# Order of masks, squares, sums, T3 of A and x transfers between the weight stages and the first pairs

### What is the reference?

```python
def reference(x, w1, w2, b2, sparse_mask, W, mask):     # x: (2, 4096, 4096) float32
    xn = (x - mean(x)) / sqrt(var(x) + 1e-5)            # over the last axis
    attn = einsum('ds,td->st', w1, w2) * sparse_mask
    y = gelu(einsum('bds,st->bdt', xn, attn) + b2)      # exact gelu
    f = einsum('bsh,oh->bso', xn, W * mask)
    return x + y + f
```

### What does the change do?

It reorders calls within the engines' lists, and moves the mask of piece 6 of W from GpSimd to VectorE. No product and no transfer is added or left out.

```diff
-POOL_MASKS = (0, 2, 4, 6)
-VECTOR_MASKS = (1, 3, 5, 7)
+POOL_MASKS = (0, 2, 4)
+VECTOR_MASKS = (1, 3, 5, 6, 7)
...
-        sum_list = ["q0", "x0", "x1", "q1", "x2", "x3", "q2", "q3", "x5", "q5", "x4", "q4"]
+        sum_list = ["q0", "x0", "x1", "q1", "x2", "x3", "q2", "q3", "q5", "x5", "q4", "x4"]
...
# TensorE, first_pair
                 run(A, place["a", 0][0], "B11", True, False, HC - 1, w_total)
-                x_sums(4)
...
-                run(B, place["a", 0][1], "B21", True, True)
+                run(B, place["a", 0][1], "B21", True, True, HC - 1, lambda: group_product(2))
...
-                run(C, place["S1", 0][0], "T1", True, False, HC - 1, lambda: group_product(2))
+                run(C, place["S1", 0][0], "T1", True, False)
...
             w_sums()
+            x_sums(4)
             first_pair()
...
# VectorE
             chain_tail(1)
+            w_mask_piece(6)
             final(("Y", 2))
             final(("Y", 3))
             w_mask_piece(7)
+            square_stat(tile_b(0))
             std_x_stat(5)
             w_combine(0)
-            square_stat(tile_b(0))
             sum_1(0)
+            square_stat(tile_a(0))
+            std_x_stat(4)
+            chain_head(2)
             w_combine(1)
-            std_x_stat(4)
+            chain_tail(2)
             sum_2(0)
-            square_stat(tile_a(0))
-            chain_head(2)
             final(("F", 0))
-            chain_tail(2)
             final(("F", 1))
...
# ScalarE
             square(tile_b(0))
+            square(tile_a(0))
             column_sums_w()
-            square(tile_a(0))
...
# GpSimd
-            x_load(tile_b(0))
             mask_load(6)
             w_load(6)
+            x_load(tile_b(0))
             w_load(7)
             mask_load(7)
...
-            mask(6)
-            combine_3(0, 4)
+            combine_3(0, 8)
             x_load(tile_b(1))
             x_load(tile_a(1))
-            combine_3(4, 8)
...
             add_gelu(("F", 3))
+            x_load(tile_b(2))
             add_prep(("C22", 0))
...
             add_snap(("C11", 0))
-            x_load(tile_b(2))
             add_prep(("C21", 0))
```

### Where does the old version spend its time?

One profiled execution on the slowest core, in us unless ns is written; L12 is line 12 of the kernel. 1 busy time (PEld: TensorE's weight loads), 2 busy tenths in 40 slices (PEclk: granted clock), 3 DMA queues, 4 the chain that ended last, 5 costly groups with the idle time before them and its releaser, 6 DMA issues.

```text
span 1144.5 us, 16175 instructions; the slowest of 8 cores (1134.3 to 1144.5 us)
## 1 busy us (share of the span) xinstructions
PE 1073.2 (94%) x5212; PEld 517.3 (45%) x5212; DVE 693.6 (61%) x592; ACT 424.9 (37%) x439; POOL 566.2 (49%) x555
## 2 busy tenths in 40 slices
PE   3789999999977799999999999999999999999997
PEld 1233444444433345444455445444555544544553
DVE  0003222224659787777777778788777877887771
ACT  0000000002334455444445555544455555544451
POOL 3111111122666666665655556665565666665663
PEclk9898999999988899999999999999999999999998
DMA  7999999999975666677767766666777666667741
GB/s 103 196 173 194 197 191 182 191 181 174 262 154 121 145 129 143 130 142 140 155 142 149 148 143 134 138 142 140 146 159 153 138 142 143 136 139 144 159 110 38
DMA packets 67618, 173.03 MB, mean 151 GB/s; under 512 B 6736, under 2 KB 24144, under 8 KB 65360
## 3 DMA queue, kind: packets, MB, share of 16 engines
q0 software_dynamic: 27920, 113.26, 56.9%
q1 hardware_dynamic: 39616, 58.74, 17.7%
HBM read 262.14 MB, written 16.78 MB: 244 GB/s over the span
## 4 chain that ended last, share of the span: by engine, by line
PE 72%; DMA 14%; POOL 4%; issue 3%; DVE 3%; ACT 1%; POOLq 0%; another core or an unknown queue 0%; SPq 0%; DVEq 0%; ACTq 0%
PE ps L443 53%; PE ps L562 14%; DMA M<-w_in 5%; DMA M<-x_in 4%; DMA AW<-W_in 3%; PE ps L594 2%; DVE S L680 2%; PE ps L424 1%; ACT M L850 1%; POOL tr L1046 1%; PE ps L406 1%; DMA out_t<-tr 1%; POOL AW L1027 1%; POOL tr L1055 1%; DMA tr<-bx_in 1%
## 5 line engine op out<-in xcount | busy, mean ns | idle before, releaser
L443 PE MATMUL ps<-AW,M 128*128 128x512 bf16 x1920 | 437.1, 383 | 7.1 <-ACT sn L892 6.4
L443 PE MATMUL ps<-TT,M 128*128 128x512 bf16 x1440 | 318.0, 380 | 5.1 <-ACT sn L892 4.7
L680 DVE TENSOR_REDUCE S<-M 128x128 f32<-128x4096 f32 x64 | 282.7, 4417 | 61.0 <-ACT M L850 47.0
L443 PEld LDWEIGHTS ps<-AW,M 128*128 128x128 bf16 x1920 | 210.4, 114 | 211.2 <-issue 36.8
L1046 POOL TENSOR_TENSOR tr<-tr,pr 128x512 f32<-128x512 f32 x128 | 174.7, 1376 | 196.2 <-ACT pr L881 160.7
L850 ACT ACTIVATE M<-M 128x4096 f32<-128x4096 bf16 x36 | 130.5, 3624 | 303.1 <-DMA M<-x_in 293.2
L443 PEld LDWEIGHTS ps<-TT,M 128*128 128x128 bf16 x1440 | 163.0, 113 | 155.0 <-issue 8.7
L562 PE MATMUL ps<-M 128*128 128x512 bf16 x832 | 182.6, 383 | 3.9 <-DMA M<-w_in 3.9
L898 ACT ACTIVATE tr<-tr 128x256 f32<-128x256 f32 (+1 forms) x124 | 52.1, 420 | 304.1 <-DVE tr L762 304.1
L614 DVE TENSOR_TENSOR AW<-ps,tr 128x512 bf16<-128x512 f32 x32 | 20.0, 683 | 205.5 <-PE ps L562 201.9
L1055 POOL TENSOR_TENSOR tr<-tr,sn 128x512 f32<-128x512 f32 x90 | 137.7, 1531 | 5.2
(11 more groups left out here) (66 smaller groups left out, 512.4 us busy)
## 6 DMA issues: line engine op xcount, KB each, us to landing
M<-x_in POOLq DMA_DIRECT2D x63, 1024.0 KB, 11.3
M<-w_in POOLq DMA_DIRECT2D x72, 512.0 KB, 21.8
tr<-bx_in SPq DMA_DIRECT2D x120, 256.0 KB, 3.7
out_t<-tr SPq DMA_DIRECT2D x120, 128.0 KB, 3.2
tr<-sm_in SPq DMA_DIRECT2D x16, 512.0 KB, 12.9
AW<-W_in POOLq DMA_DIRECT2D x8, 512.0 KB, 48.6
TT<-fm_in POOLq DMA_DIRECT2D x6, 512.0 KB, 43.4
M<-x_in POOLq DMA_DIRECT2D x2, 512.0 KB, 19.0
```

What stands on the lines that cost most here:

```text
L443: m = t.matmul(out[:, :], bchunk(blk, c), rhs(b_name, c), start=(first and c == 0), stop=(last and c == HC - 1), skip_group_check=True)
L680: v.tensor_reduce(S4v[:, i // 2 % 2, i % 2, :], xsq.rearrange("p (h k l) -> p k h l", h=8, l=4), AX.XY, ALU.add).then_inc(s_sum, 1)
```

### How fast was the old version?

| | |
|---|---|
| time, median of 3 | 1146.01 us (lowest 1145.36) |
| the profiled execution, time | 1146.0 us |
| its span, slowest core | 1144.5 us (cores 1134.3 to 1144.5) |
| PE busy | 1073.2 us, 94% |
| DVE busy | 693.6 us, 61% |
| POOL busy | 566.2 us, 49% |
| ACT busy | 424.9 us, 37% |

### What did the forecast say?

The prediction took the kernel as bound by TensorE, with four waits between 323 and 401 us to win from. Its terms, 4 + 6 + 2.5 = 12.5 us, 11 expected to last, gave 1146.0 - 11 = 1135.0 us, range 1129.0 to 1142.0.

### What happened to the run time?

The edit hardly moved the run time (-0.39%).

| | before | after |
|---|---|---|
| time, median of 6 | 1146.09 us | 1141.24 us (1138.86 to 1143.02) |
| ratio of times | | 0.9961, 95% interval 0.9946 to 0.9977 |
| span of the profiled execution, slowest core | 1144.5 us | 1137.3 us |
| mean span of its 8 cores | 1139.3 us | 1132.1 us (over all six executions 1133.6) |

The account below looks back on a forecast made before the run.

Parts of the forecast that it names:

- First term: TensorE's 5.85 us wait for piece 6's mask on GpSimd: moves to piece 7, F ends 3 to 5 us earlier.
- Second term: 4.32 us wait before T2 of the first pair, half-speed product behind it: 5 to 6 us more, about 10 in all.
- the wait that "stays": Third wait of TensorE, 4.01 us for the S1 sums: stays, as the same VectorE order leads to it, only earlier.
- Fourth term: 2.95 us wait after tile B of pair 2: its earlier load takes 2 to 3 us off, half clock perhaps 1.
- The sum: Waits of TensorE between 323 and 401 us: 4 + 6 + 2.5 = 12.5 us, of which 11 expected to last.
- for new waits: Waits expected to turn up for x5's later landing and the S1 sums, so 11 of 12.5 us last.
- The stated way to a slower kernel: Piece 7 and x5, later in their queue, or VectorE with one more mask hold F back, squeezing finals: about 1149 us.

### Why was the prediction right in its direction and wrong in its size?

The prediction was 1135.0 us, 11 us faster, and the kernel took 1141.24 us, about 4.5 us faster. Within 2% was given 95% and is what came. The forecast gain was more than twice the measured one, and that the time lies inside the range of 1129 to 1142, at its slow end, is owed to the width of the range and not to the working.

**The main cause of the measured outcome.** From about 400 us to the end both kernels take the same, 732.1 and 732.2 us. The gain is made before that, in one stretch of VectorE's list, which runs from the mask of the last weight piece (7) to the S1 statistic of pair 1. TensorE waits for this statistic ahead of the S4 sums, the short product that adds up the columns of S4. The stretch, averaged over the cores, took 48.2 us before and 42.2 after. Two things made it shorter. The mask of piece 6 went from GpSimd to VectorE with its load one place earlier, so that TensorE reached the sums of tile x5 in time and VectorE no longer waited 4.0 us for them; with this part alone in the old kernel the stretch was 44.9 us. And GpSimd's T3 of A ran in one piece ahead of the x loads, no longer beside sum_1, which took 1.21 us instead of 4.74; with this put back alone in the new kernel the stretch was 44.3 us. The new order of sums and squares was worth 0.4 us of it, less than these means resolve: with the old order put back alone it was 42.6 us. Over many executions the mean span of the cores says the same: 3.7 us under the kernel before with the mask part alone, 2.9 with all but the mask part, 3.7 with all but the T3 part, and 5.7 with the whole change.

**First term, F ends 3 to 5 us earlier because piece 6 is loaded and masked earlier.** The mechanism was right: the wait moved to piece 7, whose mask landed at 327.9 us and was multiplied at 330.0 (forecast 329.7). F, from its first product to its end, became 2.8 us shorter (its end came 3.8 us earlier from the start of the kernel, as F began 1.0 us earlier in that execution). Slightly mis-sized.

**Second term, 6 us more before the T2 product of the first pair, 10 in all, from a sum_1 that no longer meets GpSimd's T3 and from the new order.** At the T2 product this was nearly right: it starts 8.1 us earlier behind the mask of piece 7, 8.9 counted from the start of the kernel. The wait fell from 4.32 to 2.06 us and the product ran in 3.62 us instead of 5.43: on the slowest core the granted clock of that stretch is 1.00, where before it was 0.50, the 1.2 of 2.4 GHz, for the first 3.7 us of the product, behind the longer wait. Not foreseen was that the new order puts w_combine(1) beside root, GpSimd's operation that the T2 product hangs on: root took 2.67 us instead of 0.71. But the gain was read at the wrong place, and this is the step that failed first. The prediction said that the next wait, 4.01 us for the S1 statistic, "stays" and comes only earlier, so that all 10 us would carry. The S4 sums, which follow that wait, start 6.0 us earlier, 2.1 less than the T2 product and 4 less than forecast. Between the two stands VectorE's own list (w_combine, finals, combine_3, the sums and squares of pair 1), and TensorE only waits elsewhere: ahead of the T3 product the mean wait grew from 1.5 to 5.5 us, and the wait that "stays" fell from 4.4 to 2.4. That the wait ahead of the T3 product costs nothing by itself was shown by moving up the snapshot that it waited for: the T3 product started 3.0 us earlier, and the S4 sums 0.3.

The clock's part in the gain was partly given back at the same place. These are the first part of the T2 product before the change, then the T2 and T3 products after it, each on the slowest core (us, then busy us and count by engine, then the granted clock, the DMA share and GB/s):

```profile
359.50:363.20 3.70, 3.70 (x9) 1.27 (x10) 3.70 (x2) 3.70 (x2) 3.70 (x2) 0.50 0.41 124
```

```profile
352.00:356.00 4.00, 3.62 (x16) 1.73 (x16) 4.00 (x3) 3.46 (x1) 3.31 (x2) 1.00 0.26 73
362.40:366.10 3.70, 3.66 (x11) 1.42 (x12) 3.70 (x3) 0.50 (x1) 3.66 (x3) 0.59 0.21 71
```

The T2 product now has the full clock and the T3 product, behind the new wait of 6.68 us, has it at 0.59 for its first 3.7 us and takes 5.07 us, where before it took 3.6. The Trainium skill, page "TensorE: Matmul & The Clock Gate", section "Part 1: The HAM clock gate (the "warmup" mystery)", says that the gate passes either every clock pulse or half of them, depending on how busy the array has been; the trace agrees: at the one level, 1.00, sixteen matmuls took 3.62 us, and at the other, 0.50, nine filled the first 3.7 us of the T2 product before the change.

**Fourth term, 2 to 3 us and 1 of clock, from the earlier load of pair 2's tile B.** No gain of it is shown. The 2.95 us wait (1.9 us averaged) went away, but the x load now went out just ahead of the residual loads, which landed 11.5 us after issue instead of 5.0 (core 1); GpSimd waited 7.0 us per core for them instead of 1.7 before it came to the root of the variances, and TensorE waited for that and for VectorE instead. With this load alone put back late, GpSimd's waits were 2.2 us, and from the S4 sums of pair 1 to those of pair 2 it took 29.6 us, against 29.3 with the early load and 29.9 before; the mean span of the cores was 5.7 us under the kernel before with the late load and with the early one. The prediction looked at who waits for a load and not at what lands behind it.

**The sum.** 4 + 6 + 2.5 = 12.5 us added up what was to come off three waits of TensorE, with nothing lost at the wait between them, as if each were paid apart. Measured at the S4 sums of pair 2, the terms are 6.6 us together: 6.0 from the stretch, and 0.6 behind it, which is not told from zero. Cutting 1.5 us off "for new waits" did not replace following VectorE's list. The sum of landmarks also stands above the 4.5 us of the times: the mean of the cores' spans fell by 5.7 us (1139.3 in the profiled execution before, 1133.6 over six after), and the time, which the slowest core sets, lies 6.7 and 7.6 us above those means. Why the slowest core gained less than the mean stays open.

**The stated way to a slower kernel**, VectorE or the later x5 holding F back, did not come: VectorE had masked piece 6 at 318.8 us, TensorE had no wait at it, and VectorE did not wait for the sums of x5.

### What carries over to other kernels?

When an engine waits several times in a row for the same other engine, do not add up its waits: add up the work list of the engine it waits for, and ask how much shorter that list gets from one fixed event (here the landing of the last mask) to the last thing that is waited for. A wait removed ahead of that last thing comes back as a longer one behind it. And when a large transfer is moved forward, look at the small ones that are issued right behind it: a wait of 3 us that an earlier load removes can return on the engine that needed those.

### What did the runs show of the hardware?

Some elementwise work of two engines did not run side by side. sum_1 on VectorE (two bf16 inputs in SBUF) took 1.21 us by itself, and 5.85 and 5.96 us where GpSimd's T3 piece of 4.5 us ran beside it: about the sum of the two, not a shared rate. It holds in the other direction too, with a 128x2 operation: root took 0.71 us alone and 2.67 us beside VectorE's w_combine(1) of 2.29 us. That one of the two stands still agrees with the Trainium skill, page "SBUF — State Buffer", section "SBUF: two separate sides", which says that whichever of the two engines starts first holds the port pair that they share until its instruction is done, and the other is blocked; the section says it of a VectorE operation with two SBUF inputs against a GpSimd one that reads SBUF. Who is blocked does not follow from the recorded starts, though: with the mask part alone sum_1 starts at 337.34 us and GpSimd's piece at 337.71, and still sum_1 ends last, at 343.30, 1.1 us behind the piece and behind all four of its instructions, while the piece takes its usual 4.5 us. It is not all work of VectorE either: beside the same piece w_combine(1), with two SBUF inputs, took 7.03 us instead of 2.29, and a reduction of squares, with one, took 4.41 us as always. So an engine with time to spare can still lengthen the list of the engine that paces the kernel: here sum_1 by 4.6 us with one ill-placed piece, of which 2.1 us reached the S1 statistic.
